# Cross-attention with a routed feed-forward layer: the head in another order, three subtractions moved from GpSimd to VectorE, a wait placed later

## The edit

It reorders the calls of the head on TensorE, VectorE, ScalarE and GpSimd. Each product of q follows its product of k. TensorE's wait for the low parts stands no longer ahead of the first transpose: the low gate is waited for at the first logits, the low bias ahead of the experts. `split_low_up`, which makes the low parts of the shared weights (three of 128x512), is issued by VectorE and not by GpSimd. VectorE no longer waits for constants B ahead of its first copy, but after the first division; `low_weights(0)` and `shift_logits` come earlier. ScalarE applies Exp to two dummy elements as soon as its loads are issued. TensorE runs 12 products of zeros at the start and not 20. Both loads of constants stay where they were. In the diff a line of "..." is left out; the removed lists of calls stand in the kernel above.

```diff
@@ -50,7 +50,7 @@
 GROUP = 8
 BRING = 20
 GATHERS, EARLY, LATER = 8, 12, 8
-WARM = 20
+WARM = 12
 
 EW, WRING, LATE = KD * 2 * INTER, 3, 9
 EPS = 1e-5
@@ -328,14 +328,15 @@
             def second_std(b):
                 inverse_std(b, mv2, veps2, rstd2, stat2_ready, eps2_ready, rstd2_ready)
 
-            def split_low_up(c):
-
-                pool.wait_ge(up_hi, c + 1)
-                pool.tensor_tensor(w_lo[:, c, :], raw[:, c, W1:W2], w_hi[:, c, :].bitcast(F32),
-                                   ALU.subtract).then_inc(up_ready, 1)
-
-            for b in range(B):
-                first_std(b)
+            first_std(0)
+            first_std(1)
+            first_std(2)
+            pool.wait_ge(q_done, TH)
+            pool.wait_ge(k_done, TH)
+            pool.memset(weigh_t, 1.0).then_inc(ones_set, 1)
+            first_std(3)
+            second_std(0)
+            second_std(1)
             pool.wait_ge(cb_in, 16)
             pool.wait_ge(small_hi, 2)
             pool.tensor_tensor(gate_lo[:], cb[:, GW:TAB].rearrange("p (k e) -> p k e", k=KD), gate_hi[:].bitcast(F32),
@@ -343,16 +344,8 @@
             pool.wait_ge(small_lo, 1)
             pool.tensor_tensor(btab[LO:2 * LO, :], cb[LO:2 * LO, TAB:TAB + 2 * INTER], btab[LO:2 * LO, :].bitcast(F32),
                                ALU.subtract).then_inc(small_lo, 1)
-            second_std(0)
-            second_std(1)
             pool.wait_ge(small_lo, 2)
-            split_low_up(0)
-            split_low_up(1)
-            pool.wait_ge(q_done, TH)
-            pool.wait_ge(k_done, TH)
-            pool.memset(weigh_t, 1.0).then_inc(ones_set, 1)
             second_std(2)
-            split_low_up(2)
             second_std(3)
 
             last_result = pool.to_reg(CH * P - 1)
@@ -392,6 +385,8 @@
         def _(act):
             act.dma_start(ca[:], const_a).then_inc(ca_in, 16)
             act.dma_start(cb[:], const_b).then_inc(cb_in, 16)
+            act.wait_ge(consts, 1)
+            act.activation(primer[:], minus_half[:], ACT.Exp)
             act.wait_ge(ca_in, 16)
 
             def copy_q(n):
@@ -462,47 +457,46 @@
                 act.activation(weight[:], weight[:], ACT.Exp).then_inc(weight_exp_done, 1)
 
             copy_q(0)
-            split_small()
             copy_q(1)
             softmax_exp(0)
+            split_small()
             copy_xn(0)
             softmax_exp(1)
             copy_prob(0)
+            softmax_exp(2)
             copy_xn(1)
-            softmax_exp(2)
             copy_prob(1)
+            softmax_exp(3)
             copy_xn(2)
-            softmax_exp(3)
             split_up(0)
             copy_prob(2)
             copy_xn(3)
-            split_up(1)
+            high_weights(0)
             copy_prob(3)
             copy_xn2(0)
             copy_xn2(1)
-            split_up(2)
-            act.wait_ge(consts, 1)
+            split_up(1)
             act.activation(primer[:], minus_half[:], ACT.Silu)
             copy_logits(0)
+            copy_xn2(2)
+            split_up(2)
+            copy_flipped(0)
+            copy_logits(1)
             gate_step(0, 0)
-            copy_logits(1)
-            copy_xn2(2)
-            high_weights(0)
-            copy_flipped(0)
+            copy_logits(2)
+            copy_xn2(3)
             copy_flipped(1)
-            copy_xn2(3)
-            copy_logits(2)
             gate_step(1, 1)
             copy_flipped(2)
+            high_weights(1)
             copy_logits(3)
+            copy_flipped(3)
             gate_step(2, 0)
-            copy_flipped(3)
-            high_weights(1)
             gate_step(3, 1)
             gate_step(4, 0)
-            copy_goal()
             gate_step(5, 1)
             exp_weights()
+            copy_goal()
 
             def copy_x(j, par):
                 act.wait_ge(t_xt, j + 1)
@@ -594,10 +588,6 @@
 
             dve.memset(nothing, 0.0).then_inc(blank, 1)
             dve.wait_ge(ca_in, 16)
-            dve.wait_ge(cb_in, 16)
-            dve.wait_ge(warmed, 1)
-            dve.tensor_tensor(earlier, count(E, (P, E, E)), cb[:, COUNT:COUNT + E].unsqueeze(2).broadcast_to((P, E, E)),
-                              ALU.is_lt)
             def normalise(b, src, mom, inv, dst, ready, done):
                 dve.wait_ge(ready, b + 1)
                 for t in (2 * b, 2 * b + 1):
@@ -610,22 +600,6 @@
 
             def second_norm(b):
                 normalise(b, x1, mv2, rstd2, xn2, rstd2_ready, xn2_ready)
-
-            copy_k(0)
-            copy_k(1)
-            first_moments(0)
-            first_moments(1)
-            row_max(0)
-            row_max(1)
-            first_norm(0)
-            first_moments(2)
-            divide(0)
-            first_norm(1)
-            first_moments(3)
-            divide(1)
-            row_max(2)
-            row_max(3)
-            first_norm(2)
 
             def low_part(b):
                 dve.wait_ge(xhi_ready, b + 1)
@@ -783,46 +757,11 @@
                 dve.scalar_tensor_tensor(h[:, slot, :], bank[:, H3, :], raw[:, i % SC, BIAS + 1:PACK], silu[:, slot, :],
                                          ALU.add, ALU.mult).then_inc(h_ready, 1)
 
-            residual(0)
-            divide(2)
...
-            shift_logits()
-            owners()
+            def split_low_up(c):
+
+                dve.wait_ge(up_hi, c + 1)
+                dve.tensor_tensor(w_lo[:, c, :], raw[:, c, W1:W2], w_hi[:, c, :].bitcast(F32),
+                                  ALU.subtract).then_inc(up_ready, 1)
 
             def set_spread(j, slot):
 
@@ -875,15 +814,77 @@
                 dve.tensor_tensor(x1[:, 2 * n:2 * n + 2, :], bank[:, n, :].rearrange("p (t d) -> p t d", t=2),
                                   x1[:, 2 * n:2 * n + 2, :], ALU.add).then_inc(base_ready, 1)
 
+            copy_k(0)
+            first_moments(0)
+            first_moments(1)
+            copy_k(1)
+            first_norm(0)
+            row_max(0)
+            first_moments(2)
+            row_max(1)
+            divide(0)
+            dve.wait_ge(warmed, 1)
+            dve.wait_ge(cb_in, 16)
+            dve.tensor_tensor(earlier, count(E, (P, E, E)), cb[:, COUNT:COUNT + E].unsqueeze(2).broadcast_to((P, E, E)),
+                              ALU.is_lt)
+            first_norm(1)
+            row_max(2)
+            first_moments(3)
+            first_norm(2)
+            divide(1)
+            divide(2)
+            row_max(3)
+            residual(0)
+            first_norm(3)
+            residual(1)
+            divide(3)
+            second_norm(0)
+            second_norm(1)
+            residual(2)
+            low_part(0)
+            low_part(1)
+            second_norm(2)
+            split_low_up(0)
+            split_low_up(1)
+            residual(3)
+            low_part(2)
+            link(choose(0))
+            mark_chosen(0)
+            second_norm(3)
+            step(0, 0)
+            split_low_up(2)
+            low_part(3)
+            link(choose(1))
+            step(1, 1)
+            mark_chosen(1)
+            link(choose(2))
+            link(choose(3))
+            mark_chosen(2)
+            mark_chosen(3)
+            shift_logits()
+            step(2, 0)
+            place()
+            locate()
+            mark_rows(0)
+            mark_blocks()
+            mark_rows(1)
+            low_weights(0)
+            mark_rows(2)
+            mark_rows(3)
+            step(3, 1)
+            steps()
+            step(4, 0)
+            fetch_table()
+            steps_of()
+            owners()
             set_spread(0, 0)
             set_spread(1, 1)
-            low_weights(0)
-            goal_table()
-            step(5, 1)
             dve.wait_ge(down_done, SC)
             add_base(0)
             add_base(1)
+            step(5, 1)
             low_weights(1)
+            goal_table()
             weights()
             low_x(0, 0)
             low_x(1, 1)
@@ -924,7 +925,6 @@
                 pe.wait_ge(ctx_in[n], 16)
                 pe.matmul(bank[:, 5 + 2 * n, :], ca[:, WK:WK + P], ctxT[:, n * HALF:(n + 1) * HALF], start=True,
                           stop=True).then_inc(k_done, 1)
-            for n in range(TH):
                 pe.matmul(bank[:, 4 + 2 * n, :], ca[:, WQ:WQ + P], ctxT[:, n * HALF:(n + 1) * HALF], start=True,
                           stop=True).then_inc(q_done, 1)
 
@@ -936,14 +936,13 @@
                                            src[:, 2 * b + n, half * P:(half + 1) * P], ident)
                 ins.then_inc(done, 1)
 
-            for b in range(B):
+            def energies(b):
                 pe.wait_ge(q_copied, b // 2 + 1)
...
                 ins.then_inc(energy_done, 1)
-            pe.wait_ge(cb_in, 16)
 
             def turn_xn(b):
                 pe.wait_ge(xn_ready, b + 1)
@@ -1006,6 +1005,8 @@
 
                 pe.wait_ge(xlo_ready, b + 1)
                 cols = slice(b * L, (b + 1) * L)
+                if b == 0:
```

(43 more changed lines are left out.)

## The computation

```python
x = x + xattn(layernorm(x), ctx, Wq, bq, Wk, bk)
#   query = ctx @ Wq.T + bq ; key = ctx @ Wk.T + bk
#   attention = softmax(query @ key.T) ; result = layernorm(x) @ attention.T
x = x + moe(layernorm(x), ...)
#   logits = x @ gate_w.T ; scores = softmax(logits) ; 4 of 16 experts for each row, weighted
#   each expert: (silu(x @ w1.T + b1) * (x @ w3.T + b3)) @ w2.T + b2   (176 inner columns)
#   plus a shared expert of 352 inner columns for all rows
```

## Baseline

| what | value |
|---|---|
| time, median of 3 runs | 219.82 us (219.52 to 221.01) |
| profiled execution, its own time | 219.28 us |
| its span in the trace | 217.5 us |
| busy share of the span | PE 91%, DVE 64%, POOL 43%, ACT 40% |
| chain that ended last, by engine | PE 77%, DVE 8%, DMA 8%, POOL 2% |

### One profiled run, no edit

The page is one execution under the profiler, slowest core; times in us unless marked ns, Lnnn a source line. Parts: engine busy times, 40 slices in busy tenths (PEclk is TensorE's granted clock), DMA queues, the critical chain, the costliest instruction groups (busy, mean ns, idle before and its releaser), DMA issues.

```text
span 217.5 us, 4160 instructions
## 1 busy us (share of the span) xinstructions
PE 197.2 (91%) x1085; PEld 166.8 (77%) x1085; DVE 139.4 (64%) x411; ACT 87.2 (40%) x231; POOL 93.5 (43%) x106
## 2 busy tenths in 40 slices
PE   8761996999999799999999999999999999995785
PEld 5251875777897577989999999989999999983553
DVE  0672598967999838887885555665555555540585
ACT  0331575552111446667664433343434343429000
POOL 0133036500005773777747777775344334442000
PEclk9997599999999969999999999999999999999599
DMA  6970002076661587799852434444322222012996
GB/s 220 378 278 0 0 5 96 32 197 133 134 136 46 173 268 260 243 284 279 262 196 92 129 122 144 135 132 144 130 93 96 94 82 70 30 48 76 357 349 211
DMA packets 21544, 33.46 MB, mean 154 GB/s; under 512 B 3248, under 2 KB 16568, under 8 KB 21435
## 3 DMA queue, kind: packets, MB, share of 16 engines
q1 hardware_dynamic: 17443, 23.86, 35.6%
q0 software_dynamic: 3792, 8.40, 12.1%
q10 hardware_dynamic: 288, 0.93, 1.1%
HBM read 20.72 MB, written 8.26 MB: 133 GB/s over the span
## 4 chain that ended last, share of the span: by engine, by line
PE 77%; DVE 8%; DMA 8%; POOL 2%; SPq 1%; issue 1%; ACT 1%; POOLq 0%; DVEq 0%; ACTq 0%
PE bank L1141 21%; PE bank L1162 18%; PE bank L972 8%; PE bank L996 5%; PE bank L1151 5%; PE bank L1126 5%; DMA arena<-results 4%; PE bank L1133 4%; DMA spare<-ctx_t 3%; PE bank L935 2%; PE bank L961 2%; PE bank L1043 2%; PE bank L1203 2%; DVE blocks L604 1%; PE bank L1012 1%
## 5 line engine op out<-in xcount | busy, mean ns | idle before, releaser
L371 POOL DMA_INDIRECT results<-spare,goal_i x47 | 47.5, 1011 | 41.2 <-DVE spare L853 34.5
L1162 PE MATMUL bank<-arena,spare 88*128 x188 | 48.3, 379 | 0.0
L364 POOL DMA_INDIRECT blocks<-rows,fetch_i x32 | 32.2, 1006 | 33.8 <-DVE fetch_i L725 24.4
L1141 PE MATMUL bank<-split,xg_hi 128*128 x188 | 45.7, 324 | 1.0 <-DVE xg_lo L840 0.6
L1141 PEld LDWEIGHTS bank<-split,xg_hi 128*128 128x128 f32 x188 | 32.6, 188 | 1.8 <-issue 1.7
L1162 PEld LDWEIGHTS bank<-arena,spare 88*128 88x128 f32 x188 | 31.9, 190 | 2.7 <-issue 0.2
L835 DVE TENSOR_TENSOR spare<-bank,spare 128x176 f32<-128x176 f32 x47 | 16.0, 341 | 24.1 <-ACT spare L515 23.5
L1141 PE MATMUL bank<-split,xg_lo 128*128 x94 | 30.4, 323 | 0.0
L515 ACT ACTIVATE spare<-bank 128x176 f32<-128x176 f32 x47 | 14.9, 318 | 36.5 <-PE bank L1141 36.5
L510 ACT CAST xg_hi<-bank 128x256 fp32r<-128x256 f32 x47 | 17.5, 373 | 28.1 <-PE bank L1126 26.8
L853 DVE COPY spare<-bank 128x256 f32<-128x256 f32 x47 | 19.8, 422 | 13.4 <-PE bank L1162 13.3
(11 more groups left out here) (155 smaller groups left out, 283.6 us busy)
## 6 DMA issues: line engine op xcount, KB each, us to landing
xg<-blocks SPq DMA_DIRECT2D x47, 128.0 KB, 2.8
spare<-w_in SPq DMA_DIRECT2D x16, 352.0 KB, 4.2
arena<-results SPq DMA_DIRECT2D x8, 512.0 KB, 7.6
arena<-w_in SPq DMA_DIRECT2D x1, 2816.0 KB
spare<-wpack SPq DMA_DIRECT2D x3, 385.0 KB, 7.6
blocks<-xr SPq DMA_DIRECT2D x4, 256.0 KB, 6.5
rows<-blocks SPq DMA_DIRECT2D x4, 256.0 KB, 2.1
out_rows<-x SPq DMA_DIRECT2D x8, 128.0 KB, 4.0
```

The source lines that it names most:

```text
L364: pool.indirect_dma_start(out=blocks[:, t % BRING, :], out_offset=None, in_=rows[:, :], in_offset=bass.IndirectOffsetOnAxis(ap=fetch_i[:, ...
L371: pool.indirect_dma_start(out=results[:, :], out_offset=bass.IndirectOffsetOnAxis(ap=goal_i[:, j:j + 1], axis=0), in_=result[:, slot, :], ...
L1141: ins = pe.matmul(dst, a[:, par, half, :], split[:, bass.ds(e, 1), w, cols].rearrange("p a n -> p (a n)"), start=False, stop=half == KD - ...
L1162: ins = pe.matmul(dst, e_ht[:, par, half, :], w2[:, bass.ds(e, 1), half, :].rearrange("p a n -> p (a n)"), start=half == 0, stop=half == 1)
```

## On the chip

The edit saved 4.0% of the run time.

The kernel takes 212.22 us (median of 10 runs, 210.02 to 213.57), beside 220.58 us (median of 10, 218.86 to 221.78) for the kernel before in the same rounds: ratio 0.9604, 95% interval 0.9558 to 0.9651, so 8.7 us less (0.0396 of 220.58), with an interval of 7.7 to 9.75. The profiled execution took 210.05 us and its span is 208.2 us.

A forecast was written before the change was run, and what follows sets the result against it. The prediction took the head to bound the kernel where the change acts: about 6.4 us earlier by the first shared product (7.0 + 0.8 - 1.4), perhaps 1 more, 0.8 taken back, net 6.6: 213.2 us, range 210.8 to 216.2.

The forecast's parts named there:

- The wait starves VectorE: Head, 13 to 36 us: VectorE idles 7.0 us while TensorE's first transposes wait for GpSimd's low bias; nearly all closable.
- The energies come 1.5 us forward: Start of the head: earlier Exp table and q behind each k bring energies about 1.5 us forward, half of it useful.
- Two of the shared weights' low parts on VectorE cost 1.4 us: Head: two 128x512 subtractions, 0.68 us each on VectorE, ahead of the first shared product; perhaps 1 us back from GpSimd.
- The head to the first shared product: Head up to the first shared product: 7.0 + 0.8 - 1.4, about 6.4 us earlier, perhaps 1 us more.
- The routing chain is fuller: Shared product to experts: third subtraction and one expert's low weights enter VectorE's routing chain; 0.8 us taken back.
- strongest way to end slower: Before the experts: fuller routing chain idles TensorE several us, first tiles at low clock; 222.5 us; slower by over 1% 0.03.
- The expert tiles only shift: Expert tiles: bound by TensorE, they only shift in time.
- The sum of 6.6 us: Whole kernel: net gain of 6.6 us, to 213.2 us.

## Afterwards

### Why the prediction was right in the whole, and which of its terms were wrong

The main cause of the 8.7 us is the wait of TensorE for the low parts of gate and bias, which stood ahead of the first transpose although only the logits and the experts need them. GpSimd had four inverse deviations to make ahead of them (the prediction said three), so the transposes started at 19.93 us with data that was there at 14.26. With that wait moved alone in the kernel before, the kernel took 213.92 us beside 219.75 (5.8 us by the medians, 7.8 by the ratio of 0.9646, interval 0.9583 to 0.9709) and the first logits came 5.64 us earlier; with the wait put back alone in the changed kernel the time was only 0.56% below that of the kernel before (ratio 0.9944, interval 0.9905 to 0.9984).

- *The wait starves VectorE, 7.0 us idle from 13 to 36 us, nearly all closable.* Right. In the changed kernel VectorE is busy for 22.41 us of these 23, and it was for 15.96 before, so 6.45 us were closed. With the wait moved alone the lead was 6.52 us when the four second normalisations started (25.86 and 32.38 us), and 5.64 at the first logits, as GpSimd then held VectorE up more than before (below). In the waits of before (engine, line, releaser: us, times, longest) the idleness shows as one chain:

```profile
...
PE bank L935 <- POOL btab L344: 5.3, 1, 5.3
...
DVE row_inv L582 <- ACT arena L421: 5.1, 1, 5.1
...
```

  TensorE waits 5.3 us for GpSimd, and VectorE's second division waits 5.1 us for an Exp that stands on ScalarE behind the copy of the late transposes. After the change neither is there. The low clock belongs to this cause: TensorE did almost nothing from 14.6 to 19.9 us, and its granted clock was then 0.56 from 20 to 27 us (a mix of the 1.2 and 2.4 GHz levels), so that the first attention's eight products took 3.28 us, and 1.89 after the change at 1.00. With the wait moved alone the clock of that stretch was 1.00, and with the wait put back alone 0.68.

- *The energies come 1.5 us forward, 0.8 of it useful.* They came 1.10 us forward (10.89 and 9.79), so the first figure was too high; the second is right in size at the logits: with the old start in the changed kernel they came 0.9 us later (29.64 and 28.74). In the time it can't be seen (ratio 0.9615 and 0.9604).

- *Two of the shared weights' low parts on VectorE cost 1.4 us ahead of the first shared product, against perhaps 1 us given back by GpSimd.* Wrong in sign. Their price was read as VectorE's own duration (0.68 us each), without what they did to VectorE while they ran on GpSimd. One tensor_scalar of 128x256 from SBUF to SBUF takes 0.40 us on VectorE alone; beside a subtraction on GpSimd a single one took 1.38 us in the kernel before, and 2.06 us with the wait moved alone, where it lay beside a subtraction and GpSimd's memset of 32x1024 behind it. Four took 1.37 us when GpSimd had next to nothing to do, 3.12 in the kernel before and 4.00 with the wait moved alone. When the low parts were moved to VectorE on top of the moved wait, the four took 2.13 us, the first logits and the first shared product both came 1.96 us earlier, and the ratio went from 0.9646 to 0.9601, within the intervals of both. So in the old order about 2 us are given back at the first shared product and nothing is charged by then, as TensorE makes the logits while VectorE makes the low parts; at the first counts of the routing 1.34 us of it are left (47.53 and 46.19). In the new order the give-back is another one: with the low parts back on GpSimd alone the first logits came at 28.81 us and not 28.74, since there GpSimd starts them at 26.44 us, when the four normalisations end; but the third inverse deviation stood behind them, the first shared product came 1.21 us later (32.14), and the ratio was 0.971 (interval 0.9649 to 0.9771). A wait in GpSimd's queue and not VectorE's lengthened instructions was the price there.

  The trace of before had shown how VectorE's instructions lengthen: four normalisations of 3.12 us and GpSimd's two subtractions of 2.55 us, from 32.4 to 35.5 us, lie over each other, and two normalisations from 29.27 us took 0.72 us.

```profile
...
29.27 0.72 DVE L604 TENSOR_SCALAR arena<-blocks,mv,rstd 128x256 f32<-128x256 f32 x2
...
32.38 3.12 DVE L604 TENSOR_SCALAR blocks<-x,mv,rstd 128x256 f32<-128x256 f32 x4
...
```

  The Trainium skill says of the two engines, in the page SBUF — State Buffer, section Who interferes with whom, that VectorE's second pair of SBUF ports is GpSimd's too, that a tensor_scalar in a two-port mode takes it, and that whoever comes second is blocked for the whole instruction. By that rule a normalisation that starts behind a subtraction ends after it, and the trace agrees: with the wait moved alone one began at 26.51 us, beside a subtraction from 26.28 to 27.72, and took 1.37 us. Not for every GpSimd instruction: in the kernel before two normalisations that started at 29.27 us, during an inverse deviation of 128x2 (29.01 to 29.72), took 0.40 us each, so here the measurement departs from the rule. By the same section a VectorE instruction with at most one SBUF input, outside the two-port modes, is left alone, and the trace agrees again: a residual of 128x512 with its other operand in PSUM took 0.68 us beside a GpSimd subtraction of 1.30 us (with the low parts back on GpSimd, at 26.43 us).

- *The head to the first shared product 6.4 to 7.4 us earlier.* 7.54 measured, but two errors cancel in it. To the first logits the gain is 8.85 us (in the old order 5.64 for the wait and 1.96 for the low parts on top, in the new one 0.9 for the start; the rest of 0.35 is not traced, and since the low parts' engine is worth nothing at the logits in the new order, these are steps of one path and not fixed shares). Then the new order puts the second sample's logits, the third transpose and the first flip ahead of the first shared product (0.71 + 0.66 + 0.22 us on TensorE in the kernel before), so this product follows the first logits by 2.19 us and not by 0.88.

- *The routing chain is fuller, so 0.8 us are taken back behind the first shared product.* This step failed: 1.21 us came on top (8.75 earlier at the first product of an expert). From the counts to that product the changed kernel does need 0.49 us more (23.87 and 23.38). But from the first shared product to the counts it needs 1.70 us less (12.99 and 14.69). TensorE is never idle there (busy for 18.00 of the 18 us from 36 to 54 before, and for 27.00 of the 27 us from 27 to 54 after), and 1.59 us of its work, just named, are done already. This comes with the order: the four traces with the new order have 12.99 to 13.03 us, the three with the old one 14.69 to 15.32. The prediction counted what had entered the chain behind the first shared product, and not what had left it. Its strongest way to end slower, TensorE idle for several us before the experts and slow in their first tiles, did not come: TensorE was busy for 9.76 of the 10 us from 54 to 64, and the clock of the first tiles was 1.00.

- *The expert tiles only shift.* Right: 119.87 us from the first product of an expert to the last scatter before, and 118.32 after. The difference is the clock at the first tiles (0.82 from 76.5 to 86 us before, 1.00 from 67.8 to 77 after): on the chains that ended last, the first expert's up product and the last shared down product took 1.44 + 3.18 us before and 1.24 + 1.73 after. The mean clock differs between executions of one kernel, so this is no sure part of the gain; the tail from the last scatter to the end took 21.1 us before and 22.1 after.

The sum of 6.6 us was 2 us short of 8.7 by the step of the routing chain (0.8 us taken back, 1.21 us gained); the errors ahead of it cancelled, and that was luck. What stays open is the worth of the new order and the new start. The old order with the wait moved and the low parts on VectorE has a ratio of 0.9601 (interval 0.9549 to 0.9654), the whole change 0.9604; yet in the traces the whole change has its first counts at 43.92 us and the other at 46.19, and its first product of an expert at 67.79 us and the other at 70.74. The traced execution of the whole change is one of its two fastest (210.05 us, median 212.22), and its trace is the only one of the seven, the kernel before included, without a slice of lower granted clock between 50 and 90 us, so it overstates the lead behind the counts; the intervals, about 1 us to either side, leave room for a small gain or none.

### What to carry to other kernels

Put a wait for several things where the first of them is needed, and look what stands ahead of its maker in that engine's queue: here GpSimd's queue held up TensorE, and through it ScalarE and VectorE. When work moves between GpSimd and VectorE, price it by what VectorE's own lines take beside it and without it (0.40 us and up to 2.06 us here), not by its duration alone. Here two subtractions on VectorE delayed no product ahead of the routing, as TensorE had others to make meanwhile.

### What was not expected of the hardware

A tensor_scalar of 128x256 float32 on VectorE, SBUF to SBUF, took 0.40 us with GpSimd idle and up to 2.06 us beside GpSimd, whose subtractions of 128x512 took 1.09 to 1.45 us. GpSimd's memset of 32x1024, which reads nothing, does it too: beside it (0.94 us) one took 1.17 us. The page counts such an instruction as busy for all of that time. The changed kernel still pays for both kinds (its timeline):

```profile
...
13.21 1.45 DVE L578 TENSOR_SCALAR arena<-arena,row_inv 128x256 f32<-128x256 f32 x2
...
13.57 0.94 POOL L336 MEMSET spare<- 32x1024 f32 x1
...
24.46 1.99 DVE L594 TENSOR_SCALAR blocks<-x,mv,rstd 128x256 f32<-128x256 f32 x4
...
24.87 0.42 POOL L342 TENSOR_TENSOR gate_lo<-cb,gate_hi 128x32 fp32r<-128x32 f32 x1
...
25.37 0.92 POOL L345 TENSOR_TENSOR btab<-cb,btab 32x352 fp32r<-32x352 f32 x1
...
```

The first division's two scalings (L578), 0.64 us in the kernel before, take 1.45 us beside the memset, which the new order of GpSimd puts there (1.45 to 1.46 in all four traces with that order), and the four normalisations take 1.99 and not 1.37 us. Both lie in the VectorE part of the chain that ended last, so about 1.4 us (0.81 + 0.62, an estimate that no run tests) could still be had by giving these GpSimd instructions another place.

The mean granted clock of one kernel also varied between its executions by two hundredths (0.968 to 0.984 in ten of the changed kernel), and the times with it (210.0 to 212.8 us), so a single run could not have sized the smaller parts.
